# A decoder layer with expert routing: the third norm moved behind the gather, and the attention pipeline laid out in another order

**Profiler page.** How to read it: one execution, slowest core, us unless ns; L and a number is a source line. 1 busy time by engine, 2 the same in 40 slices (tenths; PEclk the granted TensorE clock), 3 DMA queues, 4 the chain that set the end, 5 groups by cost and what they waited for, 6 DMA issues and landing times.

```text
span 258.6 us, 4925 instructions
## 1 busy us (share of the span) xinstructions
PE 182.4 (71%) x1587; PEld 118.1 (46%) x1587; DVE 143.1 (55%) x350; ACT 120.2 (46%) x232; POOL 145.8 (56%) x258
## 2 busy tenths in 40 slices
PE   0877859797799989999698882201226759998660
PEld 0445444464646657685556651100213326665450
DVE  4557654767357795958365543897661334445210
ACT  2144645964848786989474423100001634454100
POOL 4179847894957899996963613600167721433341
PEclk9999986999779999999977998555555989999997
DMA  6930454547092333324314111000016999858400
GB/s 176 253 116 0 130 185 140 176 116 279 4 295 99 85 115 89 112 51 148 78 41 131 32 33 49 0 0 0 3 40 203 184 202 162 136 120 139 83 3 1
DMA packets 27543, 27.20 MB, mean 105 GB/s; under 512 B 17794, under 2 KB 23249, under 8 KB 27518
## 3 DMA queue, kind: packets, MB, share of 16 engines
q1 hardware_dynamic: 24846, 21.56, 31.7%
q0 software_dynamic: 1792, 4.49, 7.2%
q10 hardware_dynamic: 880, 0.82, 1.1%
HBM read 20.66 MB, written 3.47 MB: 93 GB/s over the span
## 4 chain that ended last, share of the span: by engine, by line
PE 44%; issue 16%; POOL 14%; DVE 14%; DMA 5%; ACT 2%; SPq 1%; DVEq 0%; POOLq 0%; ACTq 0%
PE pair L1404 8%; PE pair L1412 7%; PE pair L1107 6%; DVE pT L985 3%; DVE top L983 3%; DMA w_in<-w_dram 3%; PE pair L1259 2%; POOL rstd L455 2%; PE pair L1136 2%; PE pair L1221 2%; PE pair L1394 2%; PE pair L1122 2%; PE pair L1273 2%; PE pair L1196 2%; PE pair L1140 2%
## 5 line engine op out<-in xcount | busy, mean ns | idle before, releaser
L589 POOL DMA_INDIRECT out_dram<-ctxN,row_out x12 | 11.8, 986 | 29.3 <-DVE ctxN L1074 29.3
L1070 DVE TENSOR_TENSOR ctxT<-ctxT 128x512 f16<-128x512 f32 x14 | 9.7, 692 | 25.7 <-ACT ctxT L765 18.3
L757 ACT CAST ctxT<-pair 128x256 f16<-128x256 f32 x14 | 5.2, 371 | 37.9 <-PE pair L1394 36.1
L1404 PE MATMUL pair<-w1h,ctxT 128*128 x56 | 20.7, 412 | 2.3 <-issue 2.3
L1107 PE MATMUL pair<-wqkv,z1T 128*100 128x512 f32 x32 | 20.6, 777 | 2.2 <-ACT z1T L619 2.2
L603 ACT ACTIVATE z<-xs,nmr,rstd 100x256 f32<-100x256 f32 x24 | 13.8, 598 | 16.2 <-POOL nmr L457 13.8
L452 POOL TENSOR_TENSOR veps<-mv,eps 100x1 f32<-100x1 f32 x24 | 6.1, 253 | 21.4 <-DVE mv L781 21.2
L1093 PE MATMUL pair<-idf,z 100*128 100x100 f32 x48 | 8.1, 265 | 12.5 <-ACT z L603 12.4
L761 ACT ACTIVATE ctxT<-pair 128x512 f32<-128x512 f32 x14 | 8.4, 597 | 17.9 <-PE pair L1404 13.1
L834 DVE TENSOR_REDUCE nmax<-pair 100x8 f32<-100x800 f32 x16 | 15.1, 985 | 0.3 <-PE pair L1140 0.3
L428 POOL TENSOR_TENSOR st<-qk,st 100x256 f16<-100x256 f32 x16 | 11.6, 723 | 5.9 <-ACT st L629 5.0
(11 more groups left out here) (239 smaller groups left out, 597.3 us busy)
## 6 DMA issues: line engine op xcount, KB each, us to landing
w_in<-w_dram SPq DMA_DIRECT2D x16, 512.0 KB, 4.5
ctxT<-ctx_t_dram SPq DMA_DIRECT2D x4, 722.0 KB, 4.4
ctxN<-ctx_n_dram SPq DMA_DIRECT2D x8, 256.0 KB, 4.8
ctxN<-ctx_n_dram SPq DMA_DIRECT2D x4, 210.0 KB, 5.6
table<-z ACTq DMA_DIRECT2D x8, 100.0 KB
table<-xs SPq DMA_DIRECT2D x8, 100.0 KB
wqkv<-wqkv_t_dram SPq DMA_DIRECT2D x2, 384.0 KB, 4.4
xs<-x_dram SPq DMA_DIRECT2D x1, 600.0 KB
```

The costliest lines, as they stand in the source:

```text
L589: nc.gpsimd.indirect_dma_start(out_rows, bass.IndirectOffsetOnAxis(row_out[:, t:t + 1], 0), rows[t][:, 0:D], None, bounds_check=B * S - 1, ...
L1404: last = mm(bank[1 + b % 2], xp[b % 2][:, n], chunk(wp, b, n * F, F), start=(n == 0 and xp is xh and wp is w1hb), stop=(n == KC - 1 and xp ...
```

**Old kernel.**

| | us |
|---|---|
| time, median of 3 runs (265.59 to 267.35) | 266.11 |
| the profiled execution, its own time | 260.42 |
| its span | 258.6 |
| TensorE busy, of the span | 182.4 (71%) |
| GpSimd busy | 145.8 (56%) |
| VectorE busy | 143.1 (55%) |
| ScalarE busy | 120.2 (46%) |
| attention turns end (last logits kept) | 159.80 |
| first gather issued | 190.96 |

**Task.**

```python
# x (8, 100, 256), ctx (8, 361, 256); 16 heads of 16; 8 experts, D=256, F=512
x = x + attention(layernorm(x))          # causal, rotary positions, biases, output projection
x = x + cross(layernorm(x), ctx)         # softmax((z@W.T+b) @ (ctx@W.T+b).T) @ ctx
z = layernorm(x).reshape(800, 256)
logits = z @ Wg                          # (800, 8)
probs  = softmax(logits)
# each expert marks its 100 likeliest tokens; a token goes to the likeliest expert
# that marked it, or, if none did, to its likeliest expert
tok2exp = route(probs)
weights = probs[token, tok2exp]
for e in range(8):
    h = gelu(z @ W1[e]) @ W2[e]
    out += where(tok2exp == e, weights, 0)[:, None] * h
x = x + out
```

**Modification.**

- z3 isn't stored any more. The table in DRAM holds x2 with two more columns, minus mean times rstd and rstd, so a row has 258 words and not 512. ScalarE applies the norm to a gathered tile (`norm3(t)`), for tile t+1 between the copy and the Gelu of tile t's turn.
- The logits come from x2: each column of Wg has its mean taken off once, and the product is scaled by rstd as it is copied.
- GpSimd issues 8 gathers at first, and one more ahead of each store of a tile's output.
- The second expert product alternates between two PSUM banks.
- In the attention turns the order of the pieces, their lags and their banks are others. TensorE's second half of the row scores goes from lag 1 to 2, the second half of the column scores from 2 to 3, the values from 0 to 1, alignment from 4 to 5, aligned from 5 to 6. The loads of weights stand ahead of the rows of maxima on the DMA-issuing engine, and the splitting of w1 moves from lags 2 and 3 to 4, that of w2 from 4 to 2 and 3.

```diff
-        z1, z2, z3 = (sb(n, [S, D]) for n in ("z1", "z2", "z3"))
+        z1, z2 = (sb(n, [S, D]) for n in ("z1", "z2"))
+        rows = [old_ctx_n[:, t * DX:(t + 1) * DX] for t in range(NT)]
+        z3 = [old_ctx_n[:, NT * DX + t * D:NT * DX + (t + 1) * D] for t in range(2)]
+        table = nc.dram_tensor("table", (B * S, DX), fp32)[:]
...
             def rows_stored(b):
                 sp.wait_ge(x2_ready, b + 1)
-                sp.dma_start(table[b * S:(b + 1) * S, D:2 * D], xs[:, b, :]).then_inc(x2_stored, 16)
+                sp.wait_ge(rstd_made[2], b + 1)
+                sp.dma_start(table[b * S:(b + 1) * S, :], xs_rows[:, b, :]).then_inc(x2_stored, 16)
...
-                turn(on, 0, next_w1)
+                turn(on, 0, next_w2)
+                turn(on, 1, next_w1)
                 turn(on, 0, maxima_rows)
-                turn(on, 1, next_w2)
-                turn(on, 5, rows_stored)
+                turn(on, 7, rows_stored)
...
+            for t in range(GATHERS):
+                rows_gathered(t)
             for t in range(NT):
+                if t + GATHERS < NT:
+                    rows_gathered(t + GATHERS)
                 pool.wait_ge(out_ready, t + 1)
...
+            def norm3(t):
+                act.wait_ge(gathered[t], 16)
+                at_least(act, xT_made, t - 1)
+                nc.scalar.activation(z3[t % 2], rows[t][:, 0:D], ACT.Identity, bias=rows[t][:, D:D + 1],
+                                     scale=rows[t][:, D + 1:D + 2]).then_inc(z3_made, 1)
+
+            norm3(0)
 
             def step(a, b, c):
                 if a is not None:
                     act.wait_ge(xT_made, a + 1)
                     at_least(act, h_made, a - 1)
                     nc.scalar.copy(xh[a % 2].rearrange("p c s -> p (c s)"), bank[0][:, 0:KC * SLOT]).then_inc(xh_made, 1)
+                    if a + 1 < NT:
+                        norm3(a + 1)
...
             def logits_kept(b):
                 dve.wait_ge(lg_made, b + 1)
-                nc.vector.tensor_copy(lg[:, b, :], bank[7][0:S, 0:E]).then_inc(lg_kept, 1)
+                dve.wait_ge(rstd_made[2], b + 1)
+                nc.vector.tensor_scalar(lg[:, b, :], bank[7][0:S, 0:E], xs_rows[:, b, D + 1:D + 2], None, ALU.mult).then_inc(lg_kept, 1)
...
-            def z3_transposed(b):
-                pe.wait_ge(z3_ready, b + 1)
-                vacated(b, (ph_made_b, 1, 4), (rope_step, 1, 6), (z3T_kept, 1, -1))
-                transposed(bank[4], z3).then_inc(z3T_made, 1)
+            def x2_transposed(b):
+                pe.wait_ge(x2_ready, b + 1)
+                vacated(b, (max_made_a, 1, 5), (oT_kept, 1, 3), (lg_kept, 1, -1), (x2T_kept, 1, -1))
+                transposed(bank[7], xs[:, b, :]).then_inc(x2T_made, 1)
...
             def step(on):
+                turn(on, 2, scores_b)
+                turn(on, 3, columns_b)
+                turn(on, 1, values)
+                turn(on, 7, x2_transposed)
                 turn(on, 0, z1_transposed)
+                if on(2) == 0:
+                    set_up_b()
+                turn(on, 5, alignment)
+                turn(on, 6, aligned)
+                turn(on, 4, z2_transposed)
                 turn(on, 3, heads_a)
+                turn(on, 2, maxima_transposed)
+                turn(on, 7, logits)
                 if on(1) == 0:
                     set_up_m()
-                turn(on, 4, z2_transposed)
-                turn(on, 7, z3_transposed)
-                turn(on, 2, maxima_transposed)
+                turn(on, 3, heads_b)
                 turn(on, 1, q_transposed)
-                turn(on, 3, heads_b)
+                turn(on, 0, q_and_k)
                 turn(on, 4, g_of_z2)
-                turn(on, 5, p2_transposed)
-                turn(on, 7, logits)
-                turn(on, 0, q_and_k)
                 turn(on, 3, o_transposed)
                 turn(on, 1, k_transposed)
+                turn(on, 5, p2_transposed)
                 turn(on, 2, columns_a)
                 turn(on, 3, projected)
                 turn(on, 1, scores_a)
-                turn(on, 1, scores_b)
-                if on(1) == 0:
-                    set_up_b()
-                turn(on, 2, columns_b)
-                turn(on, 4, alignment)
-                turn(on, 0, values)
-                turn(on, 5, aligned)
...
                 if a is not None:
-                    pe.wait_ge(gathered[a], 16)
+                    pe.wait_ge(z3_made, a + 1)
...
                 if c is not None:
                     pe.wait_ge(turn_made[c % TURNS], 16 * (c // TURNS + 1))
-                    at_least(pe, out_ready, c)
+                    at_least(pe, out_ready, c - 1)
```

More of the change, by code:

```diff
@@ L16 @@
 LAGS = 7
+DX = D + 2
 LAG2 = 5
 TURNS = 3
+GATHERS = 8
 VW = DK + 1
@@ L516, in step @@
                 turn(on, 0, deviation1)
-                turn(on, 4, x_biased)
-                turn(on, 3, w1_low_b)
-                turn(on, 7, deviation3)
[L520 to L527, removed]
+                turn(on, 3, w2_low_a)
+                turn(on, 3, w2_low_b)
+                turn(on, 4, w1_low_a)
+                turn(on, 1, q_biased)
+                turn(on, 4, w1_low_b)
+                turn(on, 4, deviation2)
+                turn(on, 1, k_biased)
+                turn(on, 2, maxima_split)
+                turn(on, 1, q_low)
+                turn(on, 3, x_biased)
+                turn(on, 7, deviation3)
                 turn(on, 1, k_low)
@@ L618, in z1T_copied @@
                 at_least(act, v_made, b)
-                nc.scalar.copy(z1T[:].rearrange("p c s -> p (c s)"), bank[7][:, 0:KC * S]).then_inc(z1T_kept, 1)
+                nc.scalar.copy(z1T[:].rearrange("p c s -> p (c s)"), bank[3][:, 0:KC * S]).then_inc(z1T_kept, 1)
             def v_high(b):
@@ L623, in v_high @@
                 at_least(act, av_made[1], b - 1)
-                nc.scalar.copy(vh[:, b % 2, :, 0:DK], bank[6][0:S, 0:D].rearrange("p (h d) -> p h d", h=H)).then_inc(vh_made, 1)
+                nc.scalar.copy(vh[:, b % 2, :, 0:DK], bank[2][0:S, 0:D].rearrange("p (h d) -> p h d", h=H)).then_inc(vh_made, 1)
             def high(b, k, read):
@@ L651, in maxima_copied @@
                 at_least(act, rows_set, 48 * b)
-                nc.scalar.copy(npT[:], bank[5].bitcast(bf16)[0:3 * H, 0:S]).then_inc(npT_kept, 1)
+                nc.scalar.copy(npT[:], bank[4].bitcast(bf16)[0:3 * H, 0:S]).then_inc(npT_kept, 1)
             def columns(held):
@@ L680, in oT_copied @@
                 at_least(act, y_made, b)
-                nc.scalar.copy(oT[:].rearrange("p c s -> p (c s)"), bank[5][:, 0:KC * S]).then_inc(oT_kept, 1)
+                nc.scalar.copy(oT[:].rearrange("p c s -> p (c s)"), bank[7][:, 0:KC * S]).then_inc(oT_kept, 1)
             def z2T_copied(b):
@@ L685, in z2T_copied @@
                 at_least(act, g_made, b)
-                nc.scalar.copy(z2T[:].rearrange("p c s -> p (c s)"), bank[0][:, 0:KC * S]).then_inc(z2T_kept, 1)
+                nc.scalar.copy(z2T[:].rearrange("p c s -> p (c s)"), bank[5][:, 0:KC * S]).then_inc(z2T_kept, 1)
             def g_copied(b):
@@ L700, in exp2, with x2T_copied @@
                 at_least(act, r2_made, b)
[L701 to L706, removed]
+                nc.scalar.activation(p2[:], bank[6][0:S, 0:M], ACT.Exp, bias=nb[:], accum_out=l2[:]).then_inc(p2_ready, 1)
+            def x2T_copied(b):
+                act.wait_ge(x2T_made, b + 1)
                 at_least(act, lg_made, b)
-                nc.scalar.copy(z3c[:].rearrange("p c s -> p (c s)"), bank[4][:, 0:KC * S]).then_inc(z3T_kept, 1)
+                nc.scalar.copy(x2T[:].rearrange("p c s -> p (c s)"), bank[7][:, 0:KC * S]).then_inc(x2T_kept, 1)
             def w1_high(b):
@@ L718, in step @@
             def step(on):
+                turn(on, 6, exp2)
+                turn(on, 2, v_high)
+                turn(on, 2, qT_copied)
+                turn(on, 4, w1_high)
+                turn(on, 4, oT_copied)
+                turn(on, 5, g_copied)
+                turn(on, 2, kT_copied)
+                turn(on, 3, exp_a)
                 turn(on, 0, norm1)
                 turn(on, 3, exp_high_a)
-                turn(on, 4, w2_high)
                 turn(on, 1, q_high)
@@ L724, in step @@
                 turn(on, 3, exp_high_b)
+                turn(on, 7, x2T_copied)
                 turn(on, 4, norm2)
-                turn(on, 7, norm3)
-                turn(on, 2, w1_high)
+                turn(on, 0, z1T_copied)
+                turn(on, 1, k_high)
+                turn(on, 2, w2_high)
                 turn(on, 4, z2T_copied)
-                turn(on, 0, z1T_copied)
                 turn(on, 2, maxima_copied)
[L731 to L739, removed]
             attentions(step)
@@ L927, in step @@
                 turn(on, 0, stats1)
+                turn(on, 4, reciprocals)
+                if on(3) == 0:
+                    b_copied()
+                turn(on, 4, heads_scaled)
+                turn(on, 2, v_low)
```

(58 more changed lines are left out.)

143 lines of the change are left out of this document (69 added, 74 removed).

**Forecast.** TensorE was taken to bound the middle attention turns, so gains lay in the first and last turns and the experts: 5 + 2.1 + 4 + 2.5 - 0.6 = 13 us off 266.1, so 253 us, range 245 to 262.

**Effect.** Run time went down by 5.8%.

The changed kernel takes 247.96 us, median of 10 executions (246.22 to 251.44), against 265.65 us for the kernel before (261.25 to 268.15): a ratio of 0.9425, interval 0.9352 to 0.9498, clearly faster. The ratio and the later ratios leave disturbed executions out, the medians don't. The profiled execution took 248.4 us, span 246.7 us, against 260.42 and 258.6 before. So the two traces differ by 12.0 us and the medians by 17.7: the execution profiled before was faster than all ten that were timed, and by the ratio the gain is 5.75%, some 15 us.

A forecast was written before the change was run, and what follows sets the result against it.

The forecast's parts named there:

- The middle turns: Middle of the attention turns: TensorE busy 15.90 of 16 us, so no order of the pieces can gain there.
- the last batch: From x2 to the kept logits, 4.98 us: with the product beside the statistics, 2.1 us less.
- the first turns: First attention turns: 7.29 us in the chain waiting for a load of weights; 5 us taken off.
- the gathers: Experts: half the bytes and the pacing should remove some 2.5 us of the 3.06 us gap at 206.40.
- Most of a turn of slack for each load: First attention turns: the new order gives each load of weights this slack, behind the 5 us taken off.
- Fill and drain otherwise unchanged: First and last attention turns: the other fill and drain waits counted as unchanged on balance.
- The second bank: Last second expert products, 2.43 us apart: two banks take 0.9 off each of four, nearly 4 us with the wait in front.
- Half the bytes: Gathers among the experts: shorter rows, counted together with the pacing to remove some 2.5 us.
- strongest danger: Drain stretched by lagging pieces, ScalarE's in-order wait for the next gather stalling Gelu: about 269 us; slower by over 1%, 0.07.
- The norm: Experts: the norm of the first tile adds 0.6 us.

**Why the prediction was right, and where it was off.**

The forecast was 253 us, in a range of 245 to 262. The kernel took 247.96 us, so the direction and the range held. The middle turns, the last batch and the steps between the last outputs came as said. The term of the first turns rested on the wrong wait, that of the gathers was too small, and shorter rows showed no gain. The main cause of the gain lies behind the turns: with the old turns kept and all the rest changed, the kernel took 252.65 us against 264.58 for the kernel before. So 11.9 us came from the shorter path to the logits and from the experts, and another 4.7 us from the new turns. Within the changed kernel, issuing all gathers first again cost 6.1 us, putting the old turns back 4.7 and putting one bank back 2.2. These pieces don't add up, since in the kernel before the pacing alone gained about 2 us.

- **The middle turns, no gain.** Right: TensorE is busy 16.00 of 16 us from 84 to 100 us after the change, and from batch 2 to batch 5 the additions of the projection took 40.4 us before and 39.9 after.
- **The first turns, 5 us.** The reading and the place were wrong. I took 5 us from the 7.29 us in the chain at 30.51, but that is a load from issue to landing, and ScalarE stood idle for only 3.41 us of it. At 60 us the new kernel was 1.5 us behind. The gain appears between batch 1 and batch 2, whose additions came 18.2 us apart before and 13.1 after: there ScalarE had stood 3.83 us before its copy of w2 at 62.75, with GpSimd and TensorE behind it. At batch 2 the new kernel was 3.5 us ahead, so the term itself was 1.5 us too large. With the loads of experts 1 to 7 left out of the kernel before, the two additions came 14.4 us apart and the kernel took 258.1 us against 265.0; that also takes 7 MB off the DMA engines. The chain names one wait at a time; that a wait lies on it doesn't say that the next order gets it back there.
- **Most of a turn of slack for each load.** That isn't a change that stands alone. Moving only the loads and the splitting, in the old turns, made the kernel 272.63 us against 264.58. In engines that work in order, a piece that is moved away from one wait can stand in front of another. What exactly cost the 8 us stays open.
- **Fill and drain otherwise unchanged.** Not quite, and here luck helped. The last two additions were 11.9 us apart before and with the old turns under the new experts (11.75), and 9.6 with the new turns, a gain of some 2 us counted at nothing. From the last addition to the last kept logits were 17.7 us before, 15.8 with the short path and the old turns, 16.6 with the new turns, so 0.8 us are given back. In all the new turns gave 5.0 us at the last kept logits, the forecast's figure, but not for its reason.
- **The last batch, 2.1 us.** Right: with the old turns kept, the logits were kept at 157.69 us in place of 159.80, and x2 to logits went from 4.98 to 3.05 us.
- **The second bank, nearly 4 us.** The regular steps of 2.43 us between the last outputs went, and came back when one bank was put back. From the tenth to the last output the trace gained 3.85 us. The times say 2.2 us (250.14 with one bank, 247.96 with two), and by the ratios it is about 1.5, within the noise, so the term was too large by about half. In two other traces with two banks this stretch took 6.65 and 6.67 us and not 5.69: there TensorE waited 1.40 and 1.42 us for a transpose of h in it.
- **The gathers, 2.5 us.** The pacing works in the forecast direction, and the term was too small for the changed kernel. With all 14 gathers first that took 254.06 us, 6.1 us more, of which 4.3 lie in the experts' stretch of the trace. The first output came 24.0 to 28.2 us after the first gather in the four traces with all gathers first, and 20.5 to 22.5 in the four with pacing. The first transposes of h show the crowding: 8.3 and 8.7 us from issue to landing in two traces with all gathers first, 3.8 and 4.0 in two with pacing, though those two also had the shorter rows. The first second product began 21.6 to 25.9 us after the first gather with all gathers first and 18.4 to 20.5 with pacing, short and long rows in both groups. I had read the 3.06 us gap of one trace as the price, and that trace had the shortest such stretch of its kind. Inside that gap ScalarE stood 1.58 us before a copy whose inputs were ready; what it waited for isn't shown. Half the bytes, which I had counted too, showed no gain. Pacing also costs: the tenth and later gathers come late, and tiles 0 to 9 take 28.0 to 29.9 us with pacing, 25.8 to 27.7 without. That is the in-order wait that the forecast named as its strongest danger; ScalarE stood up to 1.4 us at a time before a late gather, and the whole stayed faster. In the kernel before, pacing alone gained only 0.7%.
- **The norm, 0.6 us.** One norm of 0.60 us stands ahead of the first tile. The others cost no time where tiles follow each other steadily: they come 2.8 us apart before and after.

The largest part of the 5 us by which the forecast was off is the sum's base. I read all terms from one profiled execution of 260.42 us and took them off a median of 266.1. The two profiled executions differ by 12.0 us, close to the 13 forecast; the medians differ by 17.7. That first execution was fast in its turns too: with the same turns and only the pacing added, another one kept the last logits 2.6 us later. A higher mean granted clock went along with shorter spans: among the 27 executions of the kernel before that show both, the lowest clock, 0.816, had 268.9 us and the highest, 0.867, had 260.0, while the changed kernel ran at 0.865 to 0.89. Why it was granted the higher clock more often stays open. The code of the turns isn't it, since with the old turns and the new experts the clock was 0.867 to 0.874 in three of four executions. With all gathers first in the changed kernel it was 0.848 to 0.866.

The DMA page of the Trainium skill ("DMA: Bandwidth & Descriptors", Queues, rings and completion order) says that each DMA engine takes turns between the queues that have work, a packet at a time. The traces agree as far as they go: the transposes, on another queue than the gathers, landed after 8.3 and 8.7 us beside all 14 gathers and after 3.8 and 4.0 with pacing. They don't show the order of the packets.

**What to carry to other kernels.**

Issue a burst of transfers only as far ahead as the consumer can use it: here a full queue of gathers delayed the transposes that share the DMA engines, and with them the first tiles, while a pace too tight makes the consumer wait, so count the stretch before and the stretch behind. When a long operation waits for a load inside an in-order engine, the engines that need its later pieces wait too. To bound the price, leave the load out, since moving its consumer alone may only swap the wait for a worse one. Read from the engine's own timeline how long it stood, and not from the length of the transfer in the chain. Before taking terms from a trace off a median, see how that execution's own time and clock lie among the others.

**What was not expected of the hardware.**

- With the DMA engines filled by 14 gathers and the transposes, a Gelu of ScalarE that needed no transfer started 6.2 us after its input was complete, in one of the four traces with all gathers first; in the changed kernel, paced, such waits were 1.75 us or less in the chain. The profile doesn't name what ended them. The page "Runtime: NRT & Kernel Launch" of the Trainium skill (Instruction fetch mechanics) says that an engine's sequencer fetches its next block of instructions over a DMA queue of its own. That is a guess here and no run isolates it: the trace shows no packet of an instruction queue between 198 and 208 us, where the Gelu stood, though the changed kernel's shows one between 223 and 224 us, as a wait of 1.66 us ended.
- One program, on one chip, ran at mean granted clocks of 0.816 to 0.867, with spans of 268.9 to 260.0 us; the shortest span, 259.5 us, came at 0.847.
- A part of the change that stands in the faster kernel (the schedule of the weights) cost 3.4% by itself.
